# Five small steps of an attention pipeline moved to earlier slots of a hand-written schedule

## The chip, the core and the metric

The kernel runs on one core of one Trainium2 chip. The metric is the device time in microseconds (us) of one execution, from the median of several. The core has five engines with queues of their own, which run their instructions in order and meet only at semaphores: TensorE (PE in the profile, its weight loads PEld), VectorE (DVE), ScalarE (ACT), GpSimd (POOL) and SyncE (SP), which here issues transfers only.

## What is computed

Two transformer layers on 16 batches of 256 tokens with 128 features. Layer 0 is a recurrent mixer with an MLP and a mixture of eight experts; layer 1 is what the change touches: an attention over 16 heads of 8 features ("L" below), and after it a mixture of four attention experts ("E"), of which each token takes the two likeliest. Every sublayer ends in a residual sum and a layer norm. Cut to what matters here:

```python
# L: attention with normed q and k
qkv = x @ W_qkv + b_qkv
q, k = rmsnorm(q, qn_w), rmsnorm(k, kn_w)          # over the 8 features of a head
attn = softmax(q @ k.T * D ** -0.5)
out = (attn @ v) @ W_proj + b_proj
# E: four attention experts, two per token
probs = softmax(x @ router_w + router_b)
_, top2 = top_k(probs, 2)
for e in range(4):
    member = (top2 == e).any(-1)
    w_tok = where(member, probs[..., e], 0.0)
    att = softmax(where(valid, q_e @ k_e.T * 0.5, -1e9))
    out += w_tok * ((att @ v_e) @ wo[e] + bo[e])
```

## The kernel before

Layer 0 and its experts take the first part of the span (to about 350 us, with the last of it running beside the first attention slots). After it comes layer 1 for the 16 batches, as a software pipeline: a period r has 24 slots i = 0 to 23, and one period finishes about one batch. Every engine has its own function `slot(r, i)` (or `follow_ups`, `jobs` called by it), and walks the same list of slots. What an engine does in which slot is written out by hand as `if i == ...`. Nothing but semaphores ties a slot of one engine to the same slot of another.

In period r the pipeline works on several batches at once: E's scores and weighted sums of batch r, E's projections of batch r + 1 (with the routing before them), L's attention of batch r + 2, the normed q and k of batch r + 5, and the end of E for batches r - 1 and r - 2.

A slot is built like this. TensorE first computes scores of slot i + 1 for the exponentials, and between them the raw score matmuls for two maxima: the second of slot i and the first of slot i + 1 (`max_scores`). These go to two banks of PSUM, one for the first and one for the second maximum. `take(bank, ...)` makes TensorE wait until the last user of a bank has freed it, so the first maximum of slot i + 1 needs VectorE to have reduced the first of slot i. Then TensorE weighs the values with the probabilities (`weigh`, in slots with i % 4 below 2), and last come the `jobs` of the slot: one or two small products, nearly all in one bank, `x0` (bank 6), which they share in turn. VectorE in slot i reduces the first maximum (L1493), evacuates what stands in the list (`evacuations`), reduces the second maximum, and then does the `follow_ups`. ScalarE does one exponential of 128x1024 (L1336) a slot, then its copies.

The parts that the change touches:

- The inverse of E's softmax sums for batch r - 1. VectorE's last evacuation of `o_e` (L1592) is in slot 2. SyncE then copies eight rows of sums into `sums_e` (L1137, slot 2), VectorE takes the reciprocal `inverse_e` (L1606, slot 6, waits for all eight), SyncE stores it to memory (L1153, slot 6) and reads it back broadcast as `on_e` (L1171, slot 7), and GpSimd multiplies `on_e` by `o_e` in slots 10, 13, 17 and 21 (L1289). The output projection of that batch, `wo` by `on_e` with the bias matmul of `bo` by `routeT`, comes in slots 2 and 6 of the next period (L1840 and after).
- The routing for batch r + 1: softmax, comparisons and members in VectorE's slots 0, 1 and 3, rank of members in slot 4 (L1528, L1529), route in slot 5 (L1534 to L1537). TensorE transposes route in slot 5 (L1799) and ScalarE copies `routeT` in slot 6 (L1424).
- The weight of batch r: TensorE multiplies `sel_weight` by `routeT` in slot 4 (L1807 to L1811), ScalarE copies it to `weight` in slot 5 (L1435); it is first used at the evacuation of slot 14.
- The inverse root for q and k of batch r + 5: in slot 17 VectorE makes a first guess with three instructions on integers and floats (L1618 to L1620), GpSimd refines it in slot 18 with three Newton steps (`root_steps`, L1243 to L1246, twelve dependent instructions), and VectorE multiplies in slot 21 (L1624).

The jobs around x0 in TensorE's slots are: 2 output projection, 3 transposes of the shift (freed by ScalarE in 4), 4 weight (freed in 5), 5 route (freed in 6), 6 output projection, and so on; slots 0 and 1 have none.

Of the kernel before, what the change touches and what calls it, by code (L numbers as in the profile page):

```python
# [224 lines left out]
def program(nc, a, out):  # L225
    with ExitStack() as ctx:
# [805 lines left out]
        with ExitStack() as ph:  # L1032
# [51 lines left out]
            def valid(b):  # L1084
                return 0 <= b < B

            def through_memory(b):


                return 0 <= b < B - 1  # L1090
# [39 lines left out]
            def attention_sync(sp):  # L1130
# [12 lines left out]
                def slot(r, i):  # L1143
                    if i == 2 and through_memory(r - 1):
                        b = r - 1
                        sp.wait_ge(E.o_ready, G * (b + 1))
                        rows_of_sums(b, E)
                    if i == 6 and through_memory(r - 1):
                        b = r - 1
                        sp.wait_ge(E.inverse_ready, b + 1)  # L1150
                        if b > 0:
                            sp.wait_ge(E.inverse_landed, J * DMA * b)
                        sp.dma_start(scratch_e.rearrange("j (c x) -> (j c) x", x=64), inverse_e[:]).then_inc(E.inverse_stored, DMA)  # L1153
                    if i in (4, 9) and valid(r):
                        b, part = r, i // 9
# [9 lines left out]
                    if i == 7 and through_memory(r - 1):  # L1165
                        b = r - 1
# [6 lines left out]
                    if i == 11 and valid(r - 2):  # L1173
                        b = r - 2
                        sp.wait_ge(s.y_ready, b + 1)
                        sp.dma_start(out[b].rearrange("(t p) d -> p t d", p=P), y[:, b % 2]).then_inc(y_stored[b % 2], DMA)
                    if i == 13 and valid(r + 2):
                        b = r + 2
# [10 lines left out]
                    if i == 17 and valid(r + 3):  # L1189
                        b = r + 3  # L1190
# [7 lines left out]
            def attention_gpsimd(pool):  # L1198
# [52 lines left out]
                def slot(r, i):  # L1251
# [16 lines left out]
                        rest_of_q(r + 1, (13, 16).index(i))  # L1268
                    if i in (14, 16):
                        rest_of_k(r + 1, (14, 16).index(i))  # L1270
                    if i == 18 and valid(r + 5):
                        root_steps(r + 5)
                    b = r + 1
                    if i == 6 and valid(b):
# [9 lines left out]
                    b = r - 1  # L1284
# [5 lines left out]
                    b = r + 6  # L1290
# [5 lines left out]
                    b = r + 5  # L1296
# [17 lines left out]
                    b = r + 4  # L1314
# [4 lines left out]
                    b = r + 2  # L1319
# [10 lines left out]
            def attention_scalar(act):  # L1330
# [41 lines left out]
                def slot(r, i):  # L1372
# [16 lines left out]
                    b = r + 6  # L1389
# [4 lines left out]
                    if entry and entry[0] is L:  # L1394
                        kind, b, blk, c = entry
# [32 lines left out]
                        act.wait_ge(s.pick_ps, b + 1)  # L1428
                        act.copy(pick[:].rearrange("p c s -> p (c s)"), x0).then_inc(s.pick_ready, 1)
                    b = r  # L1430
                    if i == 5 and valid(b):
                        if b > 1:
                            act.wait_ge(E.o_ready, G * (b - 1))
                        act.wait_ge(s.weight_ps, b + 1)
                        act.copy(weight[:, b % 2].rearrange("p c s -> p (c s)"), x0).then_inc(s.weight_ready, 1)  # L1435
# [34 lines left out]
            def attention_vector(v):  # L1470
# [53 lines left out]
                    link(v.reduce_sum(rank[:], above[:], AX))  # L1524
                    link(v.tensor_scalar(member[:], rank[:], 1.5, None, ALU.is_lt))

                def rank_of_members(b):
                    link(v.tensor_tensor(equal[:], square_matrix(member[:]), lower, ALU.mult))  # L1528
                    link(v.reduce_sum(rank[:], equal[:], AX))  # L1529

                def route_of_members(b):
                    if b > 0:
                        v.wait_ge(s.routeT_ps, b)
                    v.tensor_scalar(route[:, :, KEY_MASK:KEY_MASK + E1], member[:], -MASKED, MASKED, ALU.mult, ALU.add)  # L1534
                    link(v.scalar_tensor_tensor(route[:, :, FIRST:FIRST + E1], rank[:], 0.5, member[:], ALU.is_lt, ALU.mult))
                    link(v.tensor_tensor(route[:, :, SECOND:SECOND + E1], member[:], route[:, :, FIRST:FIRST + E1], ALU.subtract))
                    v.tensor_tensor(route[:, :, FIRST_W:FIRST_W + 2 * E1].rearrange("p t (c e) -> p t c e", c=CHOICES),  # L1537
                                    route[:, :, FIRST:FIRST + 2 * E1].rearrange("p t (c e) -> p t c e", c=CHOICES),
                                    pr[:].unsqueeze(2).broadcast_to([P, T, CHOICES, E1]), ALU.mult).then_inc(s.route_ready, 1)
# [59 lines left out]

                def follow_ups(r, i):  # L1600
                    b = r - 1
                    if i == 6 and through_memory(b):
                        v.wait_ge(E.sums_landed, 2 * J * DMA * (b + 1))
                        if b > 0:
                            v.wait_ge(E.inverse_stored, DMA * b)
                        v.reciprocal(inverse_e[:], sums_e[:]).then_inc(E.inverse_ready, 1)  # L1606
# [7 lines left out]
                        sums_of_squares(b, 0)  # L1614
                    if i == 14 and valid(b):
                        sums_of_squares(b, 1)
                    if i == 17 and valid(b):
                        link(v.tensor_scalar(ms[:], ms[:], 1.0 / HD, RMS_EPS, ALU.mult, ALU.add))  # L1618
                        link(v.tensor_scalar(rqk[:].bitcast(I32), ms[:].bitcast(I32), 1, None, ALU.arith_shift_right))
                        v.tensor_scalar(rqk[:].bitcast(I32), rqk[:].bitcast(I32), -1.0, float(ROOT_GUESS),  # L1620
                                        ALU.mult, ALU.add).then_inc(s.guess_ready, 1)
# [22 lines left out]
                    if i == 3 and valid(r + 1):  # L1644
                        members()
                    if i == 4 and valid(r + 1):
                        rank_of_members(r + 1)
                    if i == 5 and valid(r + 1):
                        route_of_members(r + 1)

                def slot(r, i):
# [26 lines left out]
            def attention_tensor(pe, take):  # L1678
# [114 lines left out]
                def jobs(r, i):  # L1793
# [7 lines left out]
                    if i == 7 and valid(b):  # L1801
# [2 lines left out]
                        for c in range(CHOICES):  # L1804
                            last = mm(x0[:, c * S:(c + 1) * S], sel_pick16[:, c, :], routeT16[:])
                        last.then_inc(s.pick_ps, 1)
                    if i == 4 and valid(r):  # L1807
                        take(6, s.weight_ready, r + 1)
                        for c in range(CHOICES):
                            last = mm(x0[:, c * S:(c + 1) * S], sel_weight[:, c, :], routeT[:, r % 4, :])  # L1810
                        last.then_inc(s.weight_ps, 1)  # L1811
# [304 lines left out]
```

## Time and profile before

| | |
|---|---|
| median of 3 runs | 1393.91 us (1389.98 to 1398.74) |
| the profiled execution | 1389.98 us, span of its instructions 1388.2 us |
| granted TensorE clock, mean over the span | 0.917 |
| busy share: TensorE, VectorE, ScalarE, GpSimd | 84%, 69%, 53%, 48% |
| one steady period of 24 slots | 57 to 59 us |

Busy time counts instructions only. In a timeline row the first number is the start in us from the span's start, the second how long the row lasts; "x2" says that the row merges two instructions in a row; in square brackets stands how long the engine idled before it and what released it. A row of the waits gives the sum, the number of waits and the longest one.

### The profile page before, as it was taken

What the parts mean: (1) busy time and instruction counts of PE and PEld (TensorE: products, weight loads), DVE (VectorE), ACT (ScalarE), POOL (GpSimd) and SP (SyncE); (2) the same over time, 40 slices, a digit from 0 to 9 for tenths busy, and PEclk for the clock granted to TensorE, in tenths of its full rate; (3) what the DMA queues carried; (4) which work ended last, traced back from release to release, by engine and by line L of the source; (5) the groups of instructions that cost most, each with busy time, mean ns of one, the idle gap of its engine ahead of it and who ended that gap; (6) DMA issues with size and microseconds to landing.
All of it is one profiled execution on the core that took longest, in us unless ns stands there. A gap on an engine that the chain in (4) does not pass through costs nothing.

```text
span 1388.2 us, 30595 instructions
## 1 busy us (share of the span) xinstructions
PE 1170.3 (84%) x11664; PEld 704.6 (51%) x11664; DVE 954.4 (69%) x2280; ACT 734.3 (53%) x1244; POOL 661.6 (48%) x1054
## 2 busy tenths in 40 slices
PE   5878787767756688999999999999999999999885
PEld 2555676654323244555555555555555555555444
DVE  4788543255438887878878778777887777747534
ACT  3654333333431447666666666666666666663641
POOL 2467533563167643644635546354463543543430
PEclk7998799887666799999999999999999999999988
DMA  9900356752001101020110202102021020110110
GB/s 344 364 25 30 119 166 199 228 166 67 19 25 25 27 11 35 10 47 4 45 35 14 47 4 45 34 14 45 6 46 34 14 47 17 32 43 7 36 38 9
DMA packets 69481, 87.53 MB, mean 63 GB/s; under 512 B 22062, under 2 KB 54104, under 8 KB 65880
## 3 DMA queue, kind: packets, MB, share of 16 engines
q1 hardware_dynamic: 65240, 77.18, 19.4%
q0 software_dynamic: 4096, 8.40, 2.0%
q8 instruction: 94, 1.54, 0.5%
q14 instruction: 51, 0.42, 0.1%
HBM read 52.16 MB, written 32.21 MB: 61 GB/s over the span
## 4 chain that ended last, share of the span: by engine, by line
PE 52%; DVE 28%; issue 5%; ACT 5%; POOL 4%; SPq 3%; DMA 2%; ACTq 0%; DVEq 0%; POOLq 0%
PE ps L1681 25%; PE ps L1761 10%; DVE mneg_e L1493 8%; PE ps L864 5%; PE ps L1784 4%; DVE mneg_l L1493 3%; POOL gathered L568 2%; DVE q L1549 2%; PE ps L960 2%; PE ps L1781 2%; DVE x_all L847 1%; DVE o_e L1592 1%; DVE v_l L1671 1%; DVE qkv L1562 1%; ACT k L1352 1%
## 5 line engine op out<-in xcount | busy, mean ns | idle before, releaser
L1336 ACT ACTIVATE probs<-ps 128x1024 f32<-128x1024 f32 x384 | 389.4, 1024 | 222.7 <-PE ps L1681 221.2
L1493 DVE TENSOR_REDUCE mneg_e<-ps 128x2 f32<-128x512 f32 x512 | 337.0, 683 | 64.2 <-PE ps L1681 59.9
L1681 PE MATMUL ps<-k_high,q_high 32*128 32x256 f16 x1024 | 165.2, 279 | 47.9 <-DVE mneg_e L1493 44.8
L1493 DVE TENSOR_REDUCE mneg_l<-ps 128x2 f32<-128x512 f32 x256 | 167.9, 682 | 46.2 <-PE ps L1681 44.6
L1761 PE MATMUL ps<-probs,v_e 128*32 128x256 f32 x2048 | 139.2, 390 | 8.2 <-ACT v_e L1361 4.9
L1681 PE MATMUL ps<-q_high,k_high 32*128 32x256 f16 x1024 | 140.7, 275 | 5.5 <-ACT probs L1336 3.5
L1681 PE MATMUL ps<-q_low,k_high 32*128 32x256 f16 x1024 | 139.6, 272 | 0.0
L1681 PE MATMUL ps<-q_high,k_low 32*128 32x256 f16 x1024 | 138.8, 270 | 0.0
L1231 POOL CAST k_high<-k 128x512 f16<-128x512 f32 x64 | 39.3, 614 | 149.8 <-ACT k L1352 149.8
L1549 DVE SCALAR_TENSOR_TENSOR q<-ps,bq,pick 128x256 f32<-128x256 f32 x128 | 56.0, 479 | 75.1 <-PE ps L1681 75.1
L1289 POOL TENSOR_TENSOR on_e<-o_e,on_e 128x512 f32<-128x512 f32 x60 | 76.2, 1273 | 48.0 <-DMA on_e<-scratch_e 48.0
L1681 PEld LDWEIGHTS ps<-k_high,q_high 32*128 32x128 f16 x1024 | 53.7, 92 | 88.6 <-DVE mneg_e L1493 67.7
L1681 PE MATMUL ps<-kT,qT 32*128 32x256 f16 x512 | 78.7, 285 | 21.5 <-DVE mneg_l L1493 19.9
L1681 PEld LDWEIGHTS ps<-q_high,k_high 32*128 32x128 f16 x1024 | 48.5, 92 | 78.2 <-issue 49.8
L551 POOL DMA_INDIRECT by_expert<-x_all,places x64 | 63.9, 999 | 49.8 <-DVE places L805 33.3
L1276 POOL CAST routeT<-routeT 21x256 f16<-21x256 f32 x16 | 6.2, 388 | 165.2 <-ACT routeT L1424 165.2
L1761 PEld LDWEIGHTS ps<-probs,v_e 128*32 128x32 f32 x2048 | 53.9, 110 | 60.8 <-issue 21.1
L568 POOL DMA_INDIRECT gathered<-by_expert,places x64 | 62.3, 974 | 40.2 <-DMA by_expert<-y_tokens 23.1
L1681 PE MATMUL ps<-x5T,wq 128*128 128x256 f32 x256 | 75.2, 418 | 4.5 <-ACT k L1352 3.8
L1761 PE MATMUL ps<-probs,v_l 128*32 128x256 f32 x1024 | 74.4, 412 | 1.2 <-DVE qkv L1562 0.3
L1236 POOL TENSOR_TENSOR k_low<-k,k_high 128x512 f16<-128x512 f32 x64 | 74.0, 1157 | 0.0
L1225 POOL TENSOR_TENSOR q_low<-q,q_high 128x512 f16<-128x512 f32 x64 | 73.9, 1155 | 0.0
(245 smaller groups left out, 2488.1 us busy)
## 6 DMA issues: line engine op xcount, KB each, us to landing
by_expert<-expert_w SPq DMA_DIRECT2D x12, 1536.0 KB, 14.2
expert_w<-in_expert_w SPq DMA_DIRECT2D x48, 321.0 KB, 3.6
on_e<-scratch_e SPq DMA_DIRECT2D x60, 256.0 KB, 4.7
tokens<-by_expert SPq DMA_DIRECT2D x48, 128.0 KB, 2.6
by_expert<-y_tokens SPq DMA_DIRECT2D x48, 128.0 KB
on_l<-scratch_l SPq DMA_DIRECT2D x128, 32.0 KB, 1.8
sums_l<-o_l SPq DMA_DIRECT2D x128, 2.0 KB
q_high<-shiftT_e SPq DMA_DIRECT2D x128, 2.0 KB
```

The costliest lines, as they stand in the source:

```text
L551: pool.indirect_dma_start(by_expert[g], bass.IndirectOffsetOnAxis(ap=places[:, n, at:at + 1], axis=0), x_all[:, at, :], None).then_inc(z.s ...
L568: pool.indirect_dma_start(gathered[:, k % 2, n, t, :], None, by_expert[g], bass.IndirectOffsetOnAxis(ap=places[:, n, k * CT + t:k * CT + t ...
L864: return pe.matmul(o, l, r, start=start, stop=stop)
L1225: pool.tensor_tensor(q_low[:, b % 2, g], q32[:, g % 2], q_high[:, b % 2, g], ALU.subtract)\
L1236: pool.tensor_tensor(k_low[:, b % 2, g], k32[:, g % 2], k_high[:, b % 2, g], ALU.subtract)\
L1289: pool.tensor_tensor(on_e[:, :, g], o_e[:, :, g], on_e[:, :, g], ALU.mult).then_inc(E.on_ready, 1)
L1336: act.activation(probs[:, probs_slot(r, i)].rearrange("p j s -> p (j s)"), s_banks(i).rearrange("p j s -> p (j s)"), ACT.Exp, scale=0.5 if ...
L1493: v.tensor_reduce(to, tiles(max_bank(k)), axis=AX, op=ALU.max, negate=True).then_inc(kind.max_used, 1)
L1549: last = v.scalar_tensor_tensor(q32[:, g % 2, c, :], x0[:, c * S:(c + 1) * S], bq[:, c, g:g + 1], pick[:, c, :], ALU.add, ALU.mult)
L1681: return pe.matmul(o, l, r, start=start, stop=stop)
L1761: last = pe.matmul(x1[ROW * j:ROW * (j + 1), to * S:(to + 1) * S], values, probs[:, probs_slot(r, first + 2 * t + j // 2), j % 2, c * S:(c ...
L1784: last = pe.matmul(x0[:, c * S:(c + 1) * S], wk[:, c, g, :], x5T[:, b % 2], start=False, stop=True, skip_group_check=True)
```

## The change

Five steps move to an earlier slot of the list; what they compute stays the same. The weight matmuls go from slot 4 to 1 and their copy from 5 to 2. The reciprocal of E's sums goes from VectorE's slot 6 to 4 and SyncE's store of it from 6 to 5. The rank of members (slot 4) and the route (slot 5) become one function in slot 4. VectorE's guess of the inverse root goes from slot 17 to 15 and GpSimd's root steps from 18 to 17. In a slot of VectorE's `follow_ups` the order is that of the code: in slot 4 the reciprocal stands first, then rank and route. In GpSimd's slot 17 the root steps stand after the rounding of q (L1220) and before the multiplication of `on_e`.

```diff
@@ attention_sync, slot
-                    if i == 6 and through_memory(r - 1):
+                    if i == 5 and through_memory(r - 1):
                         b = r - 1
                         sp.wait_ge(E.inverse_ready, b + 1)
@@ attention_gpsimd, slot
-                    if i == 18 and valid(r + 5):
+                    if i == 17 and valid(r + 5):
                         root_steps(r + 5)
@@ attention_scalar, slot
                     b = r
-                    if i == 5 and valid(b):
+                    if i == 2 and valid(b):
                         if b > 1:
                             act.wait_ge(E.o_ready, G * (b - 1))
                         act.wait_ge(s.weight_ps, b + 1)
@@ attention_vector
-                def rank_of_members(b):
+                def route_of_members(b):
+
                     link(v.tensor_tensor(equal[:], square_matrix(member[:]), lower, ALU.mult))
                     link(v.reduce_sum(rank[:], equal[:], AX))
-
-                def route_of_members(b):
                     if b > 0:
                         v.wait_ge(s.routeT_ps, b)
@@ attention_vector, follow_ups
                     b = r - 1
-                    if i == 6 and through_memory(b):
+                    if i == 4 and through_memory(b):
                         v.wait_ge(E.sums_landed, 2 * J * DMA * (b + 1))
@@
-                    if i == 17 and valid(b):
+                    if i == 15 and valid(b):
                         link(v.tensor_scalar(ms[:], ms[:], 1.0 / HD, RMS_EPS, ALU.mult, ALU.add))
@@
                     if i == 4 and valid(r + 1):
-                        rank_of_members(r + 1)
-                    if i == 5 and valid(r + 1):
                         route_of_members(r + 1)
@@ attention_tensor, jobs
-                    if i == 4 and valid(r):
+                    if i == 1 and valid(r):
                         take(6, s.weight_ready, r + 1)
```

## Rows read from the trace of the kernel before

**Rows 1.** The page, part 1: busy us, share of the span, instructions
```profile
PE 1170.3 (84%) x11664; PEld 704.6 (51%) x11664; DVE 954.4 (69%) x2280; ACT 734.3 (53%) x1244; POOL 661.6 (48%) x1054
```

**Rows 2.** Waits of TensorE, 596 to 1276 us: total, times, longest
```profile
PE ps L1681 <- DVE mneg_e L1493: 23.4, 53, 1.5
```

**Rows 3.** Timeline of VectorE, period 7, slots 4 and 5
```profile
881.70 1.29 DVE L1493 TENSOR_REDUCE mneg_e<-ps 128x2 f32<-128x512 f32 x2
882.90 0.18 DVE L1528 TENSOR_TENSOR equal<-member,tri 128x32 f32<-128x32 f32 x1
...
883.34 0.69 DVE L1493 TENSOR_REDUCE mneg_e<-ps 128x2 f32<-128x512 f32 x1
885.06 0.69 DVE L1493 TENSOR_REDUCE mneg_e<-ps 128x2 f32<-128x512 f32 x1 [1.03 <-PE ps L1681]
...
886.14 0.18 DVE L1537 TENSOR_TENSOR route<-route,pr 128x16 f32<-128x16 f32 x1
```

**Rows 4.** Timeline of TensorE, period 7, slots 2 to 5
```profile
877.65 0.34 PE L1681 MATMUL ps<-bo,routeT 21*128 21x128 f32 x1
...
882.45 0.39 PE L1681 MATMUL ps<-k_high,q_high 32*128 32x256 f16 x2 [0.21 <-DVE mneg_e L1493]
882.76 1.07 PE L1761 MATMUL ps<-probs,v_l 128*32 128x256 f32 x16
883.76 0.69 PE L1681 MATMUL ps<-routeT,sel_weight 21*128 21x256 f32 x2
...
885.04 1.07 PE L1761 MATMUL ps<-probs,v_l 128*32 128x256 f32 x16
886.47 0.38 PE L1799 MATMUL ps<-ident,route 128*21 128x128 f32 x2 [0.35 <-DVE route L1537]
```

**Rows 5.** Timeline of ScalarE, period 7, slot 5
```profile
884.98 0.59 ACT L1435 COPY weight<-ps 128x512 f32<-128x512 f32 x1 [1.45 <-PE ps L1681]
```

**Rows 6.** Timeline of SyncE, the eight issues of sums in periods 7 and 12
```profile
878.11 5.00 SPq L1137 DMA_DIRECT2D sums_e<-o_e  x8
...
1165.66 6.04 SPq L1137 DMA_DIRECT2D sums_e<-o_e  x8
```

**Rows 7.** Line L1137, 700 to 1100 us: from issue to landing
```profile
DMA to landing us min/median/max: 1.7/1.7/3.5
```

**Rows 8.** Timeline of VectorE, period 15, slot 6
```profile
1327.16 0.55 DVE L1606 RECIPROCAL inverse_e<-sums_e 128x64 f32<-128x64 f32 x1 [0.80 <-DMA sums_e<-o_e]
```

**Rows 9.** Timeline of VectorE, period 7, slots 15 to 17
```profile
909.06 1.29 DVE L1493 TENSOR_REDUCE mneg_e<-ps 128x2 f32<-128x512 f32 x2 [0.49 <-PE ps L1681]
...
915.24 1.19 DVE L1620 TENSOR_SCALAR rqk<-rqk 128x64 int32<-128x64 int32 x1
```

**Rows 10.** Timeline of VectorE, an early period: the guess with GpSimd idle
```profile
316.08 0.20 DVE L1620 TENSOR_SCALAR rqk<-rqk 128x64 int32<-128x64 int32 x1
```

**Rows 11.** Timeline of GpSimd, period 7, slots 15 to 17
```profile
910.26 1.16 POOL L1225 TENSOR_TENSOR q_low<-q,q_high 128x512 f16<-128x512 f32 x1
911.38 1.17 POOL L1236 TENSOR_TENSOR k_low<-k,k_high 128x512 f16<-128x512 f32 x1
...
915.11 1.27 POOL L1289 TENSOR_TENSOR on_e<-o_e,on_e 128x512 f32<-128x512 f32 x1
```

**Rows 12.** Timeline of TensorE, slots 16 and 18 of period 7, slot 18 of period 10
```profile
911.50 1.07 PE L1761 MATMUL ps<-probs,v_e 128*32 128x256 f32 x16
...
917.08 0.28 PE L1681 MATMUL ps<-k_high,q_high 32*128 32x256 f16 x1 [1.35 <-DVE mneg_e L1493]
...
1091.41 0.28 PE L1681 MATMUL ps<-k_high,q_high 32*128 32x256 f16 x1 [0.75 <-DVE mneg_e L1493]
```

**Rows 13.** Waits over the whole span: VectorE for the roots
```profile
DVE qkv L1624 <- POOL rqk L1246: 16.0, 4, 5.9
```

**Rows 14.** Windows of two periods: length, then busy us (instructions) of TensorE, its loads, VectorE, ScalarE, GpSimd, then granted clock
```profile
653.03:712.11 59.08, 54.71 (x648) 31.23 (x646) 46.15 (x99) 37.67 (x56) 29.59 (x48) 0.97 0.12 29
712.11:768.94 56.83, 53.09 (x648) 30.36 (x646) 45.54 (x99) 37.58 (x55) 29.62 (x48) 1.00 0.13 29
```

## Prediction

> **What bounds the kernel now.** First the page's busy shares: TensorE is busy 84% of the span, no other engine above 69% [rows 1]. Then the waits of TensorE in the steady periods (596 to 1276 us): its largest named one is VectorE's reductions of the maxima, 23.4 us in 53 pieces [rows 2]. So TensorE sets the pace, and loses time mainly where VectorE is late. The mechanism is a hand-over with one buffer each way: of the two banks of maxima, TensorE may write the first of slot i+1 (in its own slot i) only when VectorE has reduced the first of slot i. Whatever VectorE does between its two reductions and the next slot's first one ("a block") therefore has to fit under what TensorE has to do in between ("the cover"). Each move of this change is judged by that. I then read the timelines of one ordinary period (r = 7) engine by engine; its offsets repeat within 0.1 us in nearly all of periods 1 to 13. Offsets below are from 878.11, where SyncE begins to issue the eight copies of the sums [rows 6].
>
> **Weight matmuls from slot 4 to slot 1, their copy from 5 to 2.** In slot 4 they begin at 883.76 and the next weighing begins at 885.04 [rows 4]: 1.28 us for them and the scores of slot 6 together. I give them 0.8 (the ends are 0 and 1.28) and the scores the rest. In slot 1 they push all that follows back 0.8. In slot 2 the output projection, at 877.65 before [rows 4], takes the same bank x0, so now it also waits for ScalarE's copy (0.59 [rows 5]), which can only start when the matmuls are over (about 878.0): 878.1 + 0.6, so the projection starts near 878.75, 1.1 later. In slot 4 0.8 comes back. By itself: 0.3 lost per period. In slot 5 the route transposes no longer queue behind the copy of weight, but they waited longer for VectorE's route anyway (0.35 at 886.47 [rows 4]).
>
> **Slot 4 of VectorE: the reciprocal (from 6) and the route (from 5).** Shifted by 1.1, the two reductions of slot 4 (881.70, 1.29 long [rows 3]) end near 884.0. The reciprocal stands ahead of rank and route and waits for all eight copies of the sums. These are issued from 878.11 over 5.00 us, so the last begins at about 882.5, and a copy lands 1.7 after its issue [rows 6, 7]: 884.2. So VectorE idles 0.2. That it can come that early is seen in period 15, where the reciprocal did wait, 0.80 us, for this transfer [rows 8]. Then reciprocal 0.55 [rows 8], rank 0.44 (882.90 to 883.34), route 0.57 (from the end of the reduction at 885.06 to about 886.3), first reduction of slot 5 0.69 [rows 3]: 884.2 + 0.5 + 0.45 + 0.6 + 0.7 = 886.45. What TensorE has meanwhile: its matmul for that reduction was at 882.45 after a wait [rows 4], now at 883.55; then the weighing (882.76 to 883.76, so 1.0), and the scores of slot 6; it wants the bank at about 885.2. It waits 1.3 us, starts the weighing of slot 5 at 886.8 (885.04 before) and the transposes at 887.8 instead of 886.47. Net **+1.35 us** a period, everything in slots 1 to 5 included; queued behind the wait are the scores' last part, the weighing, the transposes and through them routeT. Nothing after gives it back: in slots 5 to 7 VectorE waited for TensorE (1.03 in slot 5 [rows 3]), so the reciprocal that leaves slot 6 leaves an idle place. Ends for this term: 0 (block covered) and 2.0 (cover and issue times worst). 15 periods have it (r = 1 to 15): 20 us. In some periods the eight issues are slower: 6.04 us in one of them [rows 6], 1.0 more idling; five of the fifteen are 0.5 to 1.0 longer. That adds about 4 us.
>
> A rule of the Trainium skill speaks against this edit: DMA: Bandwidth & Descriptors, Rules for kernel authors, says to issue a transfer early, compute, and wait on its semaphore late. The same page (Anatomy of one DMA) puts the fixed cost at about 2.0 us; this trace has 1.7 [rows 7], and the trace's is used. By the page's figure the estimate would be 0.3 more in each of 15 periods, 4.5 us. That a wait placed early costs VectorE is what period 15 shows [rows 8].
>
> **What the earlier reciprocal may bring.** SyncE's store moves from slot 6 to 5 but passes nothing: no other instruction of SyncE lies between. The inverse comes about 3 us earlier, so do the broadcasts and the multiplications on GpSimd in slots 10 to 21. Their user is the output projection of the next period's slot 2, a dozen slots later. I put nothing for it; below nothing is not excluded, but no wait of TensorE hangs on it.
>
> **Square-root guess from VectorE's slot 17 to 15, root steps from GpSimd's 18 to 17.** The three guess instructions on 128x64 elements last 0.20 us each when GpSimd is idle [rows 10], but 1.19 beside it [rows 9]: the third runs from 915.24 to 916.43, and GpSimd's multiplication from 915.11 to 916.38 [rows 11]. They end as the GpSimd instruction ends. In slot 17 of this period the block ends at 916.43, and TensorE stands 1.35 for the reduction after it; other periods have such waits too, down to about 0.75 [rows 12]. In slot 15 the block begins after the first of the two reductions at 909.06, at 909.7 [rows 9], just where GpSimd works without a gap: one rounding until q_low begins at 910.26, q_low until 911.42, k_low 911.38 to 912.55 [rows 11]. Three instructions, three such ends: the block is over at 912.55, 2.85 us, and the reduction it holds up at 913.2. TensorE needs that result for matmuls that were out before its weighing at 911.50 [rows 12]; now that is at 913.5, 2.0 later. The cover is poorer there: a q projection, no weighing. The delay of slot 18 goes (about 0.2 more than the wait shown, so 0.9 to 1.5). Net +0.5 to +1.1, more where the guess in slot 17 was short; I take 1.0. Eleven periods (r = 0 to 10): 11 us. Ends: -1.1 a period if slot 15 costs nothing, +2.0 if slot 18 gives nothing back. The root steps now run before GpSimd's multiplication of slot 17 instead of after it; the layer norm roots of slot 19 come behind both either way: nothing. In the four early periods VectorE waited 16.0 us for the roots [rows 13], but the chain of work there runs through GpSimd's gathers and TensorE; I put nothing, at best a few us.
>
> The Trainium skill (GPSIMD Engine Reference, Specifications) says that GpSimd's SBUF interfaces are shared with VectorE, with contention for VectorE instructions in a two-port mode. By that rule the guess belongs where GpSimd is idle, and its new place is no better than the old; the trace agrees, 0.20 against 1.19.
>
> **Sum.** 20 + 4 + 11 = 35 us. On the profiled execution's own 1389.98 us that is 1425 (1388.2 of it is the span; the 1.8 outside stays); on the median of the three runs, 1393.91, it is 1429. I predict **1427 us**, 2.4% slower.
>
> **Rivals.** (a) *The blocks are mostly covered.* If TensorE's cover in slots 4 and 15 is half a microsecond longer than I read and the sums land before VectorE asks, slot 4 costs 0.5 and the guess nothing: about +8 us, 1402. If GpSimd happened to be idle at 909.7 to 912.5, the guess would take 0.6 and slot 18's delay go, 24 - 12 = +12, 1406. For it: two covers read from timelines that merge instructions; against it: GpSimd's three instructions abut [rows 11]. (b) *Faster: VectorE's blocks are covered whole.* Then slots 4 and 15 cost nothing, slot 18's delay of about 1.1 goes in 11 periods, 12 us, and slot 5's transposes come 0.4 earlier against the 0.3 lost at slot 2, 0.1 in 15 periods, 2 us: 1394 - 14 = 1380, at the 1% line; with slot 18 at 1.5 it is 1376. It decides from the point where TensorE's work between its matmuls for one first reduction and the next is as long as the block and that reduction: 1.3 us more than I read in slot 4, 2.0 more in slot 15. For it: VectorE idles 1.03 in slot 5 [rows 3], so it isn't late now. Against: with a weighing and eight transposes as cover, slot 17's block still held TensorE for 1.35 [rows 12]. (c) *The clock.* Period 653 to 712 took 59.08 us at a granted 0.97, the next 56.83 at 1.00 [rows 14]: one stretch at 1.2 GHz costs some 2.2 us. Before, this comes in about every second period, in TensorE's thin slots 21 to 23. New waits of 1.3 and 2.0 us thin out two more places; one such stretch more in each of ten periods is 22 us: 1449. For it: the existing ones come without any single wait over 1.4 us before them; against: the wait of 1.35 in slot 18 did not bring one. (d) *The move has no effect* since both engines just reorder: within noise, 1394; this needs TensorE not to be held by single reductions, against [rows 2, 12].
>
> **How the numbers follow.** Forecast (1410 to 1440) 0.55; (c) 0.15; (a) 0.12; (b) 0.14; (d) 0.04. A measurement here tells 1% (14 us) from no change. Slower by over 1%: forecast and (c), 0.70. Within: (a), (d) and the weaker third of (b), 0.21. Faster: the rest of (b), 0.09. The range leaves out (b) and (d), 0.18, and takes in (a) and (c): 1400 to 1449.
>
> **What would show it.** Right: reciprocal of inverse_e with a short wait for the sums in most periods; a wait of TensorE for mneg_e in slot 5 of about 1.3 us, and in slot 16 of about 2; none in slot 18; the guess instructions near 1.2 us; the transposes of route with no wait for route; a period of 59 instead of 57 us. Wrong: slot 5 without a wait (then my cover is misread), guess instructions of 0.2 us (then GpSimd is elsewhere), the output projection at slot 2 not waiting for the copy of weight, or a changed count of stretches at half clock that outweighs the waits.

## The result and the profile after

The changed kernel takes 1431.95 us (median of 4 runs, 1423.19 to 1438.81), the kernel before 1391.95 (4 runs): ratio 1.027, interval 1.022 to 1.033. It is **slower**, by about 39 us, close to the 1427 predicted. The sum behind that number held in one part and failed in two others, as the rows show. The profiled execution took 1430.42 us, its span is 1428.6.

The page of the changed kernel, part 1, as [rows 1], and the largest waits of TensorE from 600 to 1300 us (total, times, longest), as [rows 2]:

```profile
PE 1195.4 (84%) x11664; PEld 714.2 (50%) x11664; DVE 953.0 (67%) x2280; ACT 733.5 (51%) x1244; POOL 661.1 (46%) x1054
```
```profile
PE ps L1678 <- DVE mneg_e L1493: 32.3, 58, 2.1
PE ps L1678 <- ACT weight L1435: 5.6, 11, 0.5
```

The instructions are the same in number. VectorE, ScalarE and GpSimd are as busy as before to within 1.4 us [rows 1], but TensorE is busy 25 us *longer* with the same 11664 matmuls: a first sign of a slower clock. Its waits for maxima grew by 9 us (23.4 before, [rows 2]), and a wait for the copy of weight is new. The wait for route (0.35 in [rows 4]) is gone.

The same period as [rows 3 to 5] (r = 7; the issues of the sums begin at 899.04 here), timelines of ScalarE, TensorE and VectorE of the changed kernel. Columns: start, us, engine, line, operation, idle time before it and what ended it.

```profile
899.34 0.58 ACT L1435 COPY weight<-ps 128x512 f32<-128x512 f32 x1 [1.73 <-PE ps L1678]
```
```profile
899.98 0.48 PE L1678 MATMUL ps<-bo,routeT 21*128 21x128 f32 x2 [0.51 <-ACT weight L1435]
904.81 0.39 PE L1678 MATMUL ps<-k_high,q_high 32*128 32x256 f16 x2 [0.21 <-DVE mneg_e L1493]
907.51 0.37 PE L1678 MATMUL ps<-kT,qT 32*128 32x256 f16 x2 [0.99 <-DVE mneg_e L1493]
908.81 0.40 PE L1796 MATMUL ps<-ident,route 128*21 128x128 f32 x2
```
```profile
904.05 1.29 DVE L1493 TENSOR_REDUCE mneg_e<-ps 128x2 f32<-128x512 f32 x2
905.26 0.54 DVE L1605 RECIPROCAL inverse_e<-sums_e 128x64 f32<-128x64 f32 x1
905.72 0.13 DVE L1529 TENSOR_TENSOR equal<-member,tri 128x32 f32<-128x32 f32 x1
...
906.58 0.18 DVE L1536 TENSOR_TENSOR route<-route,pr 128x16 f32<-128x16 f32 x1
906.68 1.28 DVE L1493 TENSOR_REDUCE mneg_e<-ps 128x2 f32<-128x512 f32 x2
```

Slots 1 to 5 went much as the prediction described them. The output projection waits 0.51 for the copy of weight. VectorE runs reductions, reciprocal, rank and route in one go, here without a wait for the sums, and TensorE stands 0.99 for the first maximum behind this block. The transposes of route start 9.77 us after the first issue of the sums, against 8.36 before (878.11 and 886.47, [rows 4, 6]): **1.41 later, where 1.35 was predicted**.

Windows of four periods of the changed kernel, each from one copy of weight to the next (columns as in [rows 14], the granted clock third from the end):

```profile
587.86:646.53 58.67, 53.34 (x648) 30.31 (x646) 45.59 (x99) 37.40 (x55) 29.54 (x48) 1.00 0.11 28
646.53:708.15 61.62, 56.46 (x648) 31.61 (x646) 45.49 (x99) 37.55 (x55) 29.56 (x48) 0.94 0.12 27
769.51:834.51 65.00, 59.08 (x648) 33.51 (x646) 45.98 (x99) 37.55 (x56) 29.62 (x48) 0.89 0.11 26
899.34:957.92 58.58, 53.34 (x648) 30.31 (x646) 45.46 (x99) 37.29 (x56) 29.59 (x48) 1.00 0.12 28
```

A period in which the clock stays at 2.4 GHz now takes 58.6 us instead of 56.8 [rows 14] to 57.1, some 1.7 more, by waits alone. But most periods are no longer of that kind. Before, they mostly alternated between 1.00 and 0.97 [rows 14]. Of the nine from 588 to 1141 us, four now have 0.94, two 0.89 and one 0.97, and these take 60.6 to 65.0; two are left at 1.00. Where the clock falls is seen in windows around slot 5 of the period before the one above:

```profile
837.00:842.50 5.50, 4.48 (x50) 1.95 (x48) 3.64 (x12) 3.72 (x5) 0.00 (x0) 1.00 0.04 6
842.50:852.70 10.20, 8.96 (x62) 5.74 (x62) 4.32 (x11) 2.05 (x4) 3.72 (x4) 0.52 0.04 8
```
```profile
843.75 0.58 PE L1678 MATMUL ps<-kT,qT 32*128 32x256 f16 x2 [2.06 <-DVE mneg_e L1493]
...
847.91 3.78 PE L1678 MATMUL ps<-wo,on_e 128*128 128x128 f32 x16
```

TensorE waited 2.06 us for the maximum behind the reciprocal. In this period the sums came late, and VectorE idled 0.97 for them. The clock falls inside that wait, and from there it is at 1.2 GHz for some 10 us. The same place in the eleven periods from 588 to 1255 us: in four of them TensorE waits 1.26 to 2.07 us, and in each a stretch at 1.2 GHz begins in the wait or within half a microsecond of its end; in the other seven it waits 0.99, and such a stretch begins in four. In the kernel before none begins there. So a wait of 1 us may or may not bring one, and what decides it is not shown. From 520 us to the end of the span the mean granted clock is 0.94, against 0.98 before.

The moved guess, timelines of VectorE, GpSimd and TensorE of the changed kernel in slots 15 to 18, as [rows 9, 11, 12]:

```profile
932.04 0.18 DVE L1617 TENSOR_SCALAR ms<-ms 128x64 f32<-128x64 f32 x1
932.26 0.49 DVE L1618 TENSOR_SCALAR rqk<-ms 128x64 int32<-128x64 int32 x1
932.78 1.08 DVE L1619 TENSOR_SCALAR rqk<-rqk 128x64 int32<-128x64 int32 x1
```
```profile
932.06 0.64 POOL L1231 CAST k_high<-k 128x512 f16<-128x512 f32 x1 [2.50 <-ACT k L1352]
932.66 1.15 POOL L1225 TENSOR_TENSOR q_low<-q,q_high 128x512 f16<-128x512 f32 x1
```
```profile
932.05 1.13 PE L1678 MATMUL ps<-x5T,wq 128*128 128x256 f32 x4 [0.23 <-ACT k L1352]
934.52 0.28 PE L1678 MATMUL ps<-k_high,q_high 32*128 32x256 f16 x1 [0.80 <-DVE mneg_e L1493]
939.65 1.16 PE L1678 MATMUL ps<-wproj,on_l 128*128 128x128 f32 x8 [0.34 <-ACT kT L1455]
```

The block is 1.8 us long, not 2.85, and TensorE waits 0.80, not 2.0. The first instruction slips in 0.02 us ahead of k_high. The second ends at 932.75, as k_high does (932.70), and the third at 933.86, as q_low does (933.81): two such ends instead of three. The wait in slot 18 is gone. From the q projection of slot 15 to wproj of slot 18 TensorE takes 7.60 us; before it was 7.74 in the period of [rows 12] and 7.37 in the one before that. In this place the move costs nothing.

### The profile page after: what moved, and what is told of

It is laid out like the page before. It is cut to its first block, busy times and chain, and to the rows that moved or that the text cites. A ratio compares the mean times of both kernels' runs of the same rounds, so it can differ in the third digit from the quotient of the medians.

```text
span 1428.6 us, 30595 instructions
## 1 busy us (share of the span) xinstructions
PE 1195.4 (84%) x11664; PEld 714.2 (50%) x11664; DVE 953.0 (67%) x2280; ACT 733.5 (51%) x1244; POOL 661.1 (46%) x1054
## 4 chain that ended last, share of the span: by engine, by line
PE 51%; DVE 27%; ACT 6%; issue 5%; POOL 4%; SPq 4%; DMA 2%; ACTq 0%; DVEq 0%; POOLq 0%
PE ps L1678 24%; PE ps L1758 11%; DVE mneg_e L1493 8%; PE ps L864 5%; PE ps L1781 4%; DVE mneg_l L1493 3%; POOL gathered L568 2%; DVE q L1548 2%; PE ps L960 2%; SPq L1137 2%; PE ps L1778 2%; DVE o_e L1591 1%; DVE x_all L847 1%; PE ps L1896 1%; DVE v_l L1668 1%
## 5 line engine op out<-in xcount | busy, mean ns | idle before, releaser
L1758 PEld LDWEIGHTS ps<-probs,v_e 128*32 128x32 f32 x2048 | 54.0, 110 | 60.6 <-issue 22.7
L1758 PE MATMUL ps<-probs,v_l 128*32 128x256 f32 x1024 | 80.6, 440 | 1.1 <-DVE qkv L1561 0.3
L1781 PE MATMUL ps<-x5T,wk 128*128 128x256 f32 x256 | 74.1, 417 | 0.0
```

The costliest lines, as they stand in the source:

```text
L1758: last = pe.matmul(x1[ROW * j:ROW * (j + 1), to * S:(to + 1) * S], values, probs[:, probs_slot(r, first + 2 * t + j // 2), j % 2, c * S:(c ...
L1781: last = pe.matmul(x0[:, c * S:(c + 1) * S], wk[:, c, g, :], x5T[:, b % 2], start=False, stop=True, skip_group_check=True)
```

## The experiments

Each ratio is to the kernel before, run beside it on the same chip. "Clock" is the median over the executions of a kernel of the granted clock over the whole span: before 0.914 to 0.917 by group of runs, changed 0.901 (1.00 is 2.4 GHz throughout). Experiments 1 to 4 take the change apart, 5 and 6 put one part back, and 7 to 12 test causes.

**1. Only the reciprocal moved.**

```diff
-                    if i == 6 and through_memory(r - 1):   # SyncE, store
+                    if i == 5 and through_memory(r - 1):
-                    if i == 6 and through_memory(b):       # VectorE, reciprocal
+                    if i == 4 and through_memory(b):
```

> Kernel before with one part of the change: the reciprocal of E's sums in VectorE's slot 4 instead of 6, SyncE's store in 5 instead of 6. Theory 1 (a VectorE block in slot 4 delays the first maximum of slot 5, which TensorE waits for): VectorE arrives 4.8 us after the first issue of the sums, they land at 6.1, so it idles 1.3 us in 15 periods; rank and the first reduction follow at 7.7, TensorE wants it at 6.6 and waits 1.1; the transposes of route come 0.75 us later than before, 11 us in all: 1.008, and more if the clock falls at the new wait. Theory 2 (the cost lies in the clock alone, waits are absorbed): no change while no further stretch at half clock appears.

Measured: 1436.92 us, ratio 1.030 (1.022 to 1.037), clock 0.896. This one move costs as much as the whole change. Line L1606 in its trace, and VectorE and TensorE in one ordinary period:

```profile
L1606 DVE RECIPROCAL inverse_e<-sums_e x15: 552/553/554, 540.2 to 1374.7; 128x64 f32<-128x64 f32 x15
...
  DMA sums_e<-o_e: 28.2, 15
```
```profile
908.15 0.55 DVE L1606 RECIPROCAL inverse_e<-sums_e 128x64 f32<-128x64 f32 x1 [1.29 <-DMA sums_e<-o_e]
```
```profile
909.84 0.37 PE L1681 MATMUL ps<-kT,qT 32*128 32x256 f16 x2 [0.86 <-DVE mneg_e L1493]
911.18 0.62 PE L1799 MATMUL ps<-ident,route 128*21 128x128 f32 x2
...
912.97 3.78 PE L1681 MATMUL ps<-wo,on_e 128*128 128x128 f32 x16
```

The reciprocal waits for the sums in all 15 periods, 28.2 us together. Of that, 0.86 reaches TensorE here, and the transposes come 9.20 us after the first issue of the sums (901.98), 0.84 later than before: the expected 0.75. Times 15 that is 12 us, yet 46 were lost. Part of the rest is more waiting: in other periods the sums come later and the reciprocal waits up to 2.7 us, over all 15 some 9 us more than 15 times 1.29. The last row tells where more went: sixteen matmuls of wo in 3.78 us, at 1.2 GHz, beside 2.05 before. Of the ten periods from 599 to 1213 us not one is left at a clock of 1.00. The expectation of 1.008 missed because it took every period for an ordinary one and priced the wait without the clock behind it.

**2. Only rank and route moved** (both in slot 4), **3. only weight moved** (matmuls 4 to 1, copy 5 to 2), **4. only the root guess moved** (VectorE 17 to 15, GpSimd 18 to 17).

```diff
# 2, VectorE
-                    if i == 5 and valid(r + 1):
+                    if i == 4 and valid(r + 1):
                         route_of_members(r + 1)
# 3, ScalarE and TensorE
-                    if i == 5 and valid(b):
+                    if i == 2 and valid(b):
-                    if i == 4 and valid(r):
+                    if i == 1 and valid(r):
                         take(6, s.weight_ready, r + 1)
# 4, GpSimd and VectorE
-                    if i == 18 and valid(r + 5):
+                    if i == 17 and valid(r + 5):
-                    if i == 17 and valid(b):
+                    if i == 15 and valid(b):
```

> Kernel before with rank and route both in VectorE's slot 4. Theory 1: the block grows by 0.57 us, the first maximum of slot 5 is ready 6.5 us after the first issue, TensorE wants it at 6.6: covered. The transposes no longer wait for route and come 0.43 earlier in 15 periods: 6 us faster, 0.995. If covers are 0.5 shorter than I read: same as before.

> Kernel before with the weight matmuls in slot 1 and their copy in slot 2. Theory 1: the output projection of slot 2 waits 0.5 for the copy and starts 1.4 later, 0.8 comes back in slot 4, and in slot 5 the route, which was late by 0.35, takes up part of the rest: 0.1 to 0.6 a period, 2 to 9 us: 1.001 to 1.006. Rival (moving work out of slot 4 frees TensorE): 0.997.

> Kernel before with VectorE's guess in slot 15 instead of 17 and GpSimd's root steps in 17 instead of 18. The prediction's step: the guess takes 2.85 us beside GpSimd and TensorE waits 2.0 in slot 16: 11 us slower, 1.008. What the trace of the changed kernel says: guess 1.75 us, wait 0.80 in slot 16 for one of 0.72 to 1.35 less in slot 18: within 3 us of before, 0.998 to 1.002.

Measured: route 1386.26 us, ratio 0.998 (0.994 to 1.002); weight 1393.75, 1.002 (0.999 to 1.005); guess 1394.28, 0.999 (0.996 to 1.003). None can be told from no change. The prediction's 11 us for the guess are refuted (they would be 1.008). In the traces the transposes of route start 7.93 us after the first issue of the sums with route moved, 0.43 earlier than before, as expected; 8.91 with weight moved, 0.55 later, where the prediction gave that move 0.3; and 8.36 with the guess moved, as before. Periods of the weight kernel at clock 1.00 take 57.2 to 58.0, against 56.8 to 57.1.

**5. The changed kernel with the reciprocal and its store back in slot 6, and 6. with the guess back in 17 and the root steps in 18.**

```diff
# 5, VectorE; SyncE's store 5 to 6
-                    if i == 4 and through_memory(b):
+                    if i == 6 and through_memory(b):
# 6, VectorE; GpSimd's root steps 17 to 18
-                    if i == 15 and valid(b):
+                    if i == 17 and valid(b):
```

> The changed kernel with only the reciprocal and its store put back into slot 6 (VectorE and SyncE); weight, route and root guess stay moved. Theory 1, from the run that moved the reciprocal alone: it is the wait for the sums ahead of rank and route that costs everything, so this recovers nearly all of the 40 us: ratio 1.000 to 1.007 of the kernel before, TensorE's wait behind the reductions of slot 5 about 0.6 us instead of 1.0 to 2.1. The prediction's own sum would leave 11 us of the root guess and, for block and weight, about 0.7 us x 15 = 10: ratio 1.015. Rival: the edits only cost together (each hides under a cover that the others use up), so 1.015 to 1.02.

> The changed kernel with the square-root guess put back to VectorE's slot 17 and the root steps to GpSimd's slot 18; weight, route and reciprocal stay moved. The prediction's own term says 1.0 us a period, 11 us less than the changed kernel: ratio 1.019 of the kernel before. From the traces (the stretch from the q projection of slot 15 to wproj of slot 18 took 7.60 us changed, 7.37 and 7.74 before) the term is nothing: ratio 1.025 to 1.030.

Measured: reciprocal back 1392.1 us, ratio 1.003 (1.000 to 1.006), clock 0.9225. Guess back 1435.43, 1.032 (1.027 to 1.036), clock 0.8985. So the reciprocal is what costs, alone or among the other moves, and with the guess back nothing is won. The two undo runs and experiments 1 and 4 agree from both sides.

The trace of 5 shows how the cost is made up. TensorE in slot 5 of an ordinary period, whose first issue of the sums is at 820.60:

```profile
828.67 0.37 PE L1678 MATMUL ps<-kT,qT 32*128 32x256 f16 x2 [0.58 <-DVE mneg_e L1493]
829.97 0.40 PE L1796 MATMUL ps<-ident,route 128*21 128x128 f32 x2
```

With the reciprocal back in its old place the transposes still start 9.37 us after the first issue, 1.01 later than before. So of the 1.41 of the changed kernel, 1.01 comes from weight and route together, and the reciprocal adds 0.40, not the 0.84 that it costs alone. In the changed kernel it waits for late sums in six periods, 3.5 us in all. Its waits are then worth 0.40 x 15 + 3.5, about 10 us, while the runs give it 34 (ratios 1.027 and 1.003) to 40 us (medians). The granted clock differs by 0.0215 between the two kernels, by the slope below about 21 us. What the reciprocal costs among the other moves is so, by this estimate, more the clock than the waiting.

One thing in 5 stays open. Its full periods at clock 1.00 take 58.0 to 58.4 us (six of them), some 1.3 more than before, and 1.01 x 15 would be 15 us. Its clock is higher than before's (0.9225 against 0.917), which by the slope below gives back 5. The ratio shows 4 us (0 to 8). No run settles the rest.

**7. The changed kernel with TensorE's wait filled.** Two matmuls that nobody needs, 1.06 us together (the rows count each twice), ahead of the wait for the first maximum in slot 5. Nothing else moves.

```diff
                     for n in range(3):
                         scores(*at, 1, n)
+                        if n == 0 and i == 5 and valid(r) and valid(r + 1):
+                            pe.wait_ge(E.shiftT_ready, 2 * r + 1)
+                            for c in range(CHOICES):
+                                mm(x0[:, c * S:(c + 1) * S], wq[:, c, 0, :], x5T[:, (r + 1) % 2])
                         if n < T:
                             max_scores(*at, 0, n)
```

> The changed kernel with two fp32 matmuls of 128x64 more (about 0.5 us each at full clock; their result is overwritten unread), which TensorE runs in slot 5 just ahead of its wait for the reduction in VectorE's slot 5, so that the wait shrinks from 1.0 to 2.1 us to 0 to 1.1 and nothing on VectorE or in the transfers changes. Theory A: a share of the loss is not the wait but the TensorE clock that falls to 1.2 GHz behind it (23 stretches after 520 us instead of 10, some 14 us): with the wait filled the stretches that begin behind slot 5 vanish, ratio 1.015 to 1.020 of the kernel before, faster than the changed one. Theory B: the clock falls for another reason: stretches stay, ratio 1.027, as the changed kernel, or up to 1.035 where the filling is longer than the wait.

Measured: 1406.55 us, ratio 1.011 (1.006 to 1.017), clock 0.923. **With more work in it the kernel is 22 to 25 us faster** (1.6% of 1390 by the ratios, 1431.95 - 1406.55 by the medians). Timeline of TensorE in slot 5, and windows of three periods:

```profile
895.24 1.13 PE L1678 MATMUL ps<-x5T,wq 128*128 128x256 f32 x4
896.30 0.39 PE L1678 MATMUL ps<-kT,qT 32*128 32x256 f16 x2
896.62 1.07 PE L1758 MATMUL ps<-probs,v_l 128*32 128x256 f32 x16
897.62 0.40 PE L1796 MATMUL ps<-ident,route 128*21 128x128 f32 x2
```
```profile
709.45:768.64 59.19, 54.40 (x652) 31.00 (x650) 45.39 (x99) 37.43 (x55) 29.66 (x48) 1.00 0.12 28
829.74:888.12 58.38, 54.34 (x652) 30.97 (x650) 45.28 (x99) 37.33 (x55) 29.96 (x48) 1.00 0.13 29
888.12:948.26 60.14, 55.83 (x652) 31.29 (x650) 45.79 (x99) 37.53 (x56) 29.55 (x48) 0.97 0.13 28
```

The filling takes the place of the wait, and the matmuls behind it start without one. The periods are as long as the changed kernel's own at clock 1.00 (58.4 to 59.2), so the lateness of VectorE is still all there. What is gone, from 600 to 1290 us, are the periods at 0.94 and 0.89, and no stretch at 1.2 GHz begins in slot 5. The sums wait in six periods as before (4.2 us together, 3.5 in the changed kernel), so nothing changed on that side. It was even faster than theory A expected. This run separates the two halves of the loss: some 1.6% hangs on the clock and 1.1% on the waits. As its clock is 0.923, above the 0.917 of the kernel before, the waits may be worth up to 0.4% more and the clock that much less.

**8. Experiment 1 with the sums landing early**: SyncE issues two of the eight row copies, so the other rows of the sums, and with them part of the normalization, are left out.

```diff
-                    for j in range(J):
+                    for j in range(1 if kind is E else J):
-                        v.wait_ge(E.sums_landed, 2 * J * DMA * (b + 1))
+                        v.wait_ge(E.sums_landed, 2 * DMA * (b + 1))
+                        v.memset(sums_e[:], 1.0)   # once, at the start
```

**9. The reciprocal only one slot earlier**: 6 to 5, in VectorE and SyncE.

```diff
-                    if i == 6 and through_memory(b):
+                    if i == 5 and through_memory(b):
```

> The kernel before with the reciprocal moved to VectorE's slot 4 and its store to slot 5, as in the run that moved it alone, but SyncE issues only one pair of the row copies of the sums instead of all (the other rows of sums_e hold 1.0 from a memset at the start), so that part of the normalization is left out. The sums land about 3 us after the first issue, some 3 us before VectorE asks. Theory 1: the wait for the late copies is the cause; without it the reciprocal is a block of 0.55 us that TensorE's work covers: ratio 0.998 to 1.003, no wait of the reciprocal, about 10 half-clock stretches. Rival: it is the position of the reciprocal ahead of rank and route, not the transfer: ratio 1.01 or more. Second rival: the earlier inverse disturbs what follows (store, broadcasts, GpSimd): 1.01 or more with TensorE's waits elsewhere than in slot 5.

> The kernel before with the reciprocal only one slot earlier, 6 to 5, its store in SyncE's slot 5. VectorE comes to it about 6.95 us after the first issue of the sums, which land at 6.1, in slow periods at 7.1: waits of 0 to 0.2 us instead of 1.2 to 2.7. Theory 1 (wait is the cause): block of 0.55 and hardly a wait, ratio 1.000 to 1.006, TensorE's route transposes 0.1 to 0.6 later than before. Rival (any reciprocal ahead of route costs, through the chain route - transposes): 1.015 or more.

Measured: two copies 1390.24 us, ratio 1.001 (0.998 to 1.004), clock 0.916; slot 5 1389.01 us, 1.001 (0.997 to 1.005), clock 0.920. VectorE of 8 in slot 4, then of 9 in slot 5:

```profile
880.85 1.29 DVE L1493 TENSOR_REDUCE mneg_e<-ps 128x2 f32<-128x512 f32 x2
882.06 0.54 DVE L1606 RECIPROCAL inverse_e<-sums_e 128x64 f32<-128x64 f32 x1
```
```profile
878.27 0.69 DVE L1493 TENSOR_REDUCE mneg_e<-ps 128x2 f32<-128x512 f32 x1 [1.03 <-PE ps L1681]
878.88 0.55 DVE L1606 RECIPROCAL inverse_e<-sums_e 128x64 f32<-128x64 f32 x1
```

In the same slot 4, ahead of the same instructions, the reciprocal costs nothing when its data are there. One slot later the data are there anyway (in 13 of 15 periods no wait at all, 1.0 us in the other two), and its 0.55 us go into the place where VectorE idled 1.03 for TensorE. So for the reciprocal moved alone neither its position nor the earlier inverse matters: it is the wait for the copies, 1.2 to 2.7 us in experiment 1. Nor does the earlier inverse bring anything that can be told. For the changed kernel the wait for the copies is not shown to be the cause: there the reciprocal waits 3.5 us in all, and no run gives it early sums with the other moves in place. The rule that the prediction quoted from the Trainium skill (DMA: Bandwidth & Descriptors, Rules for kernel authors: issue early, wait late) agrees with experiments 1 and 9: 1.030 for the early wait, 1.001 for the later one.

**10 and 11. The kernel before with a wait of its own filled**: one matmul nobody needs in slot 22, ahead of a wait of 0.5 us, where the kernel before falls to half clock in about every second period; in 11 a second one in slot 23.

```diff
+                        if n == 0 and i == 22 and valid(r + 1) and valid(r + 2):   # 11: i in (22, 23)
+                            take(7, s.x5T_ready, r + 2)
+                            for _ in range(1):
+                                mm(x1[:, 0:S], wq[:, 0, 0, :], x5T[:, (r + 1) % 2])
```

> The kernel before with one fp32 matmul of 128x64 rows more (0.5 us, written to the free bank x1 and read by nobody), which TensorE runs in slot 22 just ahead of its wait of 0.5 us for the first maximum. Tests the clock without any of the change in it. Theory A: the half-clock stretches that the kernel before has in slots 21 to 23 of about every second period (2.2 us each) follow a thinly used stretch, and filling a wait takes them away: 7 to 9 fewer stretches, ratio 0.988 to 0.996. Theory B: they come from something else (time since the last one, heat): same count of stretches, ratio 1.000 to 1.004.

> The same with one such matmul in slot 22 and one in slot 23, where the wait is only about 0.2 us, so that it costs up to 0.3 us in each of 15 periods, 4 us. Theory A: if one matmul was too little to keep the clock, two do: ratio 0.990 to 0.998; if one already did, 0.003 above that run. Theory B: 1.003 to 1.007.

Measured: 1398.37 us, ratio 1.006 (1.003 to 1.009), clock 0.917; and 1410.73 us, 1.014 (1.010 to 1.019), clock 0.9185. Both come out slower, which neither theory had, and the timeline of TensorE in 10 says why: the bank was not free.

```profile
932.77 0.70 PE L1681 MATMUL ps<-x5T,wq 128*128 128x256 f32 x2 [1.10 <-DVE o_e L1592]
```

VectorE still reads o_e out of x1 there, and the filling itself waited for that, 1.10 us in place of 0.5. These two runs do not decide between the theories of the clock, as the filling brought a longer wait with it. From 600 to 1130 us their profiles have three stretches at 1.2 GHz each, against five before; but experiment 9, which fills nothing, has three there too.

**12. The same single matmul of experiment 10 in a place that is free**, the upper half of x0.

```diff
+                            pe.wait_ge(s.x5T_ready, r + 3)
+                            for _ in range(1):
+                                mm(x0[:, S:2 * S], wq[:, 0, 0, :], x5T[:, (r + 1) % 2])
```

> The last two fillings were not what they were taken for: their bank x1 was not free, since VectorE's o_e of that slot still reads it, so the filling waited up to 1.1 us itself and delayed the maximum. Here the same single matmul goes to the upper half of x0, free once ScalarE has copied x5T (926.09 in period 7 of the kernel before); it can run from about 926.2 to 926.65, just inside the wait that ends at 926.72. Theory A (the clock falls behind thinly used stretches, and a filled wait keeps it): fewer stretches at half clock in the full periods, no longer period, ratio 0.990 to 0.997. Theory B (this wait has nothing to do with it): as many stretches, ratio 0.999 to 1.003.

Measured: 1391.15 us beside 1392.59, ratio 0.997 (0.995 to 1.000), clock 0.9175 beside 0.914. The ratio lies in the gap between the two theories, and its interval reaches into both. From 648 to 1054 us its profile has four periods of seven at a clock of 0.97, so the stretches of slots 21 to 23 did not go. It is the only version here whose interval ends below 1, and by less than the 1% that the prediction asked of a difference. No version tried is faster than the kernel before by more than that.

## The prediction, step by step

**The slot 1 to 5 term held in size.** It was made of the copy of weight that the projection waits for (seen: 0.51), of a block of reciprocal, rank and route between two pairs of reductions (seen, 905.26 to 906.68, 1.4 long, where 1.55 was predicted), and of a wait of TensorE behind it (0.99, predicted 1.3). Net 1.41 a period against 1.35. Periods at full clock are 1.7 longer; times 15 that is 26 us, against 24 predicted for this term with the slow issues. The reciprocal waits for late sums in six periods, 3.5 us together, where the prediction had 4 us in five. The 0.2 that it gave every period did not come: the reductions end 6.2 us after the first issue, not 5.9, and the sums are there. The 2.0 us that the prediction quotes from the Trainium skill (DMA: Bandwidth & Descriptors, Anatomy of one DMA) is fitted there to transfers that GpSimd issues. These are issued by SyncE, and the sum went by their own 1.7 [rows 7].

**Its division among the edits was less sure than its sum.** The prediction gave weight 0.3 and the rest to the block in slot 4. Moved alone, the reciprocal waits in all 15 periods and costs as much as the whole change (experiment 1); with weight moved too it waits in six. The reductions then come 1.4 us later, and the transfer gets that time. By the start of the transposes, route alone gives 0.43, weight alone costs 0.55, the two with the guess 1.01, and the reciprocal 0.84 alone and 0.40 on top of them. The costs of such edits do not add: one delay is another's cover.

**The step that failed is the guess**, together with the clock, which the sum left at nothing. The prediction had "three instructions, three such ends: the block is over at 912.55, 2.85 us" and took 1.0 us in each of eleven periods, 11 us. The block takes 1.8 us, one GpSimd end fewer, TensorE waits 0.80 instead of 2.0, and the wait of slot 18 goes in exchange. Moved alone it gives 0.999, put back 1.032 where 1.019 would follow. The term is nil. That VectorE's instruction is held beside GpSimd was right: 0.18 us for the first, 1.08 for the third. The Trainium skill (GPSIMD Engine Reference, Specifications: interfaces to SBUF shared with VectorE) agrees with these two rows.

**The clock was left out of the sum, as rival (c).** It had 0.15 and the words "one such stretch more in each of ten periods is 22 us". That is in the main what happened (eight of eleven periods have one that begins in slot 5), and it cost 15 to 22 us. The lower end is worked out so: over the 62 executions of the kernel before that ran beside experiments 1 to 9, the time falls 0.98 us per 0.001 of granted clock (correlation -0.87), and the median clock went from 0.916 to 0.901. That slope within one kernel is taken here for the step between two, so this end is an estimate. The upper end is experiment 7. The reason given against (c), that the wait of 1.35 in slot 18 brought no such stretch, was read from one place and did not carry over to another: waits of 0.99 us in slot 5 brought one in four periods of seven.

So the 39 us are about 17 to 24 of waits and the rest clock, where the prediction had 24 of waits in slots 1 to 5, 11 of the guess and none of the clock. Two errors of opposite sign, 11 and 15 to 22, leave the number close, and that is luck. What the rows support is the mechanism of slot 4.

**The earlier inverse brings nothing**: predicted, and experiments 8 and 9, both at 1.001, show nothing of it.

## What to carry to other kernels

A cheap instruction that waits for a transfer holds its engine for the whole wait, and everything queued behind it: move it only to where its data have landed in every period, the slow ones too. Before adding up the parts of a change, ask which wait one part lengthens and another part already covers, and test each part both ways, moved alone and put back alone: here the two disagree on what the reciprocal's waits are worth (0.84 and 0.40 us a period). Price a new wait of TensorE of 1 us and more twice, for the time itself and for a clock that may be at half speed behind it.

## What the runs showed of the hardware

The granted clock answered to single waits of about 1 to 2 us ahead of the matmuls of slot 5: TensorE stood 2.06 us, and the 10.2 us from inside that wait ran at 0.52, the level of 1.2 GHz. It did so in all four periods with 1.26 us or more and in four of seven with 0.99. Adding 1.06 us of useless matmuls in that place made the changed kernel 1.6% faster, and no such stretch was left there (experiment 7). The same trick at a wait of 0.5 us in slots 21 to 23 gave 0.3% at best and left the stretches there (experiment 12), so what brings those about stays open.

Executions of one and the same kernel differ by up to 1.5% (1381 to 1402 us before), and most of that goes with the granted clock.
